# Reordering all five engines of a two-layer FFN, attention, FFN kernel, with other PSUM banks and other dummy matmuls

## Chip, cores and metric

The kernel runs on the 8 NeuronCores of one Trainium2 chip. The metric is device time in microseconds (us) of the slowest core, the median of several executions. Every core works on its own four samples and never talks to another core.

## What is computed

The input x is 32 sequences of 256 tokens with 128 channels. Three residual blocks follow one another, each on a layer-normalised x:

```python
x = x + 0.5 * ffn(layernorm(x))      # first FFN
x = x + attn(layernorm(x))           # attention
x = x + 0.5 * ffn(layernorm(x))      # second FFN, same weights

# ffn: two layers (128 -> 512 -> 128, ReLU between), each a "mole":
gates = softmax(x @ Rw)              # 3 experts per token
z  = einsum('bsd,edr->ebsr', x, A)   # rank 8 per expert
y  = x @ W + b + (1/8) * einsum('ebsr,erh->bsh', z * gates, Bm)

# attn: 16 heads, q and k of 16, v of 8 channels
qf, kf = taylor_exp(q), taylor_exp(k)          # [1, x/rrd, (x (x) x)/(rd*sqrt 2)]
A = tril(qf @ kf.T)                            # = 0.5 * (1 + q.k/4)^2 + 0.5
y = (A @ v) / (row sums of A) ; y @ Wo
```

## The kernel before, in words

Each core holds four samples of 256 tokens (two tiles of 128). All weights and activations are kept as a float16 high part plus a float16 low part, so a product is three matmuls: high by high, high by low, low by high. A high part is a copy that ScalarE makes out of PSUM (`xT_hi`, `h_hi`, `qk_hi`, `v_hi`, `yT_hi`), a low part the difference that VectorE takes of the same PSUM bank (`xT_lo`, `h_lo`, `qk_lo`, `v_lo`, `yT_lo`).

A sample passes, in a feed-forward block: `stats`, `mean_var` on VectorE; `rstd` on GpSimd; `norm` on VectorE (or, after `rstd_and_shift`, on ScalarE); `xT` on TensorE (two transposes); `hidden_hi`, `hidden_lo` for two halves k of the 512 hidden channels; `z1_hi`, `z1_lo` (27 columns: 24 adapter inputs and 3 gate logits); then `logits` (VectorE), `exps` (ScalarE), `gates` (VectorE, six small instructions), `zsT` (transposes on TensorE and a copy), `adapters1`, `h_hi`, `h_lo`, and the second layer `second_hi`, `second_lo` with its own gates, `zsT(2, s)`, `adapters2`, and the residual. Gates are worked out in rounds: round 0 serves layer 1 of samples 0 and 1, round 1 serves layer 2 of sample 0 and layer 1 of sample 2, and so on.

In attention a sample passes `xT`, `v`, `project_hi`/`project_lo` for q and k, `stack` (16 transposes for each of q and k in two halves of eight), eight pairs of `scores` (L528) that ScalarE squares into G (`square`, L500), a causal `mask` on GpSimd (L518), `head_sums`, `ytok`, `normalise`, `yT`, `output` and a residual.

There is no planner at run time: each engine's program is written out by hand, step by step, with explicit semaphore waits (`wait_ge`). The order of the calls in the blocks `block.gpsimd`, `block.vector`, `block.scalar` and `block.tensor` is the order in which the engine works. An instruction that waits holds up everything behind it on its engine. The eight PSUM banks are given out by the tables handed to `FeedForward` and `Attention`; a score pair uses the bank in the table and the next one. Before a bank is written again, its last reader must be done, and the waits of the TensorE program also see to that.

`warm_up` in the tensor block issues matmuls on a zeroed tile, whose result nobody reads. They fill places where TensorE would wait. Before, 21 of them stand in the program, 13 with 512 columns ahead of the first transpose and 8 with 256 columns inside the first layer of the first FFN.

Of the kernel before, what the change touches and what calls it, by code (L numbers as in the profile page):

```python
# [11 lines left out]
P = 128  # L12
# [13 lines left out]
WS = 4.0  # L26
# [27 lines left out]
class Norm:  # L54


    def __init__(self, nc, ctx, name, mem):
# [15 lines left out]
        self.xn_act = sem("xn_act")  # L73

# [35 lines left out]
    def gpsimd(self, e, ops):  # L110
# [12 lines left out]
        ops.rstd, ops.rstd_and_shift = rstd, rstd_and_shift  # L123
# [244 lines left out]
class Attention(Norm):  # L368


    def __init__(self, nc, ctx, name, mem, banks):
# [10 lines left out]
        self.hi_again_act = sem("hi_again_act")  # L382
        self.stack_ps = sem("stack_ps")
# [234 lines left out]
def program(nc, x, first, stack1, second, stack2, attention, out):  # L618
    with ExitStack() as ctx:
# [5 lines left out]
        def sem(name):  # L625
# [20 lines left out]
            for w in (m.awh, m.awl))  # L646
# [82 lines left out]
        def _(pool):  # L729
# [73 lines left out]
            a.mask(1, 6)  # L803
            pool.wait_ge(att.squares, 16)
# [19 lines left out]
            pool.wait_ge(ff2.variance, 2)  # L824
            f2.rstd(1)
# [5 lines left out]
            a.mask(3, 2)  # L831
            pool.wait_ge(att.squares, 28)
# [10 lines left out]
            f2.rstd(2)  # L843
# [8 lines left out]
        def _(dve):  # L852
# [17 lines left out]
            f1.mean_var(0)  # L870
            dve.wait_ge(ff1.rstd, 1)
            f1.norm(0)
            dve.wait_ge(x_in[1], 16)
            f1.stats(1)
            dve.wait_ge(w1_hi, 1)
            low_part(m.w1l[:, 0:256], m.w1h[:, 0:256], first_in[:, ZW + 0:ZW + 256], WS, w1_made)
            dve.wait_ge(ff1.stats, 2)
            f1.mean_var(1)
            dve.wait_ge(ff1.xT_hi, 1)
            f1.xT_lo(0)  # L880
            dve.tensor_scalar(m.arh[:, :], first_in[:, 0:ZW], WS * WS, None, ALU.mult).then_inc(ar_hi, 1)
            dve.wait_ge(ar_hi, 1)
            low_part(m.arl[:, :], m.arh[:, :], first_in[:, 0:ZW], WS * WS, ar_made)
            dve.wait_ge(w1_hi, 2)
            low_part(m.w1l[:, 256:512], m.w1h[:, 256:512], first_in[:, ZW + 256:ZW + 512], WS, w1_made)
            dve.wait_ge(ff1.rstd, 2)
            f1.norm(1)
            dve.wait_ge(b1_hi, 1)
            low_part(m.b1s[LOW, :], m.b1s[LOW, :], stack1_in[LOW, :], row_scale[LOW, 0:1], b1_made)
            dve.wait_ge(x_in[2], 16)  # L890
            f1.stats(2)
            dve.wait_ge(ff1.xT_hi, 2)
            f1.xT_lo(1)
            dve.wait_ge(ff1.stats, 3)
            f1.mean_var(2)
            dve.wait_ge(ff1.z1_ps, 2)
            f1.logits(0)
            dve.wait_ge(b2_hi, 1)
            low_part(m.b2s[LOW, :], m.b2s[LOW, :], stack2_in[LOW, :], row_scale[LOW, 1:2], b2_made)
            dve.wait_ge(ff1.exps, 1)  # L900
            f1.gates(0)
            low_part(m.w2l[:, :, :], m.w2h[:, :, :], second_in[:, :, :], WS, w2_made)
            dve.wait_ge(aw_hi, 1)
            low_part(m.awl[:, :], m.awh[:, :], aw_in[:, :], WS, aw_made)
            dve.wait_ge(ff1.xT_hi, 3)
            f1.xT_lo(2)
            dve.wait_ge(ff1.h_hi, 1)
# [943 lines left out]
```

## Time and profile before

| | us |
|---|---|
| median of 3 executions | 99.26 |
| lowest, highest | 99.22, 99.53 |
| the profiled execution's own time | 100.08 |
| span of its slowest core (core 5) | 98.4 |
| spans of the eight cores | 96.6 to 98.4 |
| busy: TensorE, VectorE, ScalarE, GpSimd | 87.3, 76.5, 66.5, 35.7 |

The span runs from the first to the last instruction of a core; the profiled execution's own time is 1.68 us longer than the span of its slowest core. PE is TensorE's matmuls, PEld its weight loads, DVE is VectorE, ACT is ScalarE, POOL is GpSimd. PEclk is the granted TensorE clock: 1.00 is 2.4 GHz, 0.50 is 1.2 GHz. In a timeline row stand the start, the duration, the engine, the line and the operands, and in brackets how long the engine stood idle ahead and for whom. Rows of the same kind are merged (x4). Matmuls are pipelined, so the time that one takes up on TensorE is the distance from its start to the next start, and not its duration.

### The profile page before, as it was taken

The page shows a single profiled execution, that of the slowest core. Times are in us where ns is not written, and L with a number is a line of the kernel's source. Part 1 is how long each engine was busy: PE and PEld are TensorE (multiplying, and loading weights), DVE is VectorE, ACT ScalarE, POOL GpSimd, SP SyncE. Part 2 cuts the span into 40 slices and gives each one's busy share as a digit, 9 for nine tenths or more (in the row PEclk, how much of TensorE's full clock was granted, in tenths as well). Part 3 has the DMA queues.
Part 4 walks back from the last instruction along what each step waited for, and adds up shares of the span by engine and source line. Part 5 has one row for each costly group of instructions (what it writes and reads, how often), then busy time and mean ns, then how long its engine had stood idle before and what let it go on. Part 6 is the DMA issues. An engine that isn't in the chain of part 4 may idle for free.

```text
span 98.4 us, 2776 instructions; the slowest of 8 cores (96.6 to 98.4 us)
## 1 busy us (share of the span) xinstructions
PE 87.3 (89%) x1117; PEld 64.9 (66%) x1117; DVE 76.5 (78%) x269; ACT 66.5 (68%) x130; POOL 35.7 (36%) x74
## 2 busy tenths in 40 slices
PE   4979839989989989899999999999999999999550
PEld 1336628977588775656688567666568997799420
DVE  4359989479959999996868426988978997986971
ACT  6943597522768799979989989899971423565230
POOL 4502370400402005787523773379950202000220
PEclk9999996699999999999999999999999999999998
DMA  2798000000000000000000000000000000000014
GB/s 62 111 280 260 1 3 7 0 0 0 0 0 13 0 0 0 7 0 0 0 7 0 0 7 0 0 10 0 0 7 0 0 7 0 0 0 0 7 54 160
DMA packets 1965, 2.46 MB, mean 25 GB/s; under 512 B 224, under 2 KB 1600, under 8 KB 1952
## 3 DMA queue, kind: packets, MB, share of 16 engines
q1 hardware_dynamic: 1952, 2.28, 8.2%
q8 instruction: 9, 0.15, 0.6%
q14 instruction: 4, 0.03, 0.1%
HBM read 1.76 MB, written 0.52 MB: 23 GB/s over the span
## 4 chain that ended last, share of the span: by engine, by line
PE 50%; DVE 30%; ACT 6%; DMA 5%; POOL 3%; issue 2%; SPq 1%
PE ps L528 26%; PE ps L302 14%; PE ps L562 6%; DMA first_in<-first 5%; DVE ff_hl L252 4%; DVE qk L436 2%; DVE att_bn L82 2%; DVE x_sb L257 2%; DVE ff_zs_sb L245 2%; PE ps L532 2%; DVE att_xn_sb L94 1%; PE ps L325 1%; PE ps L597 1%; DVE q_stack L443 1%; DVE k_stack L443 1%
## 5 line engine op out<-in xcount | busy, mean ns | idle before, releaser
L500 ACT ACTIVATE G<-ps 128x768 f32<-128x768 f32 x32 | 24.3, 823 | 1.1 <-PE ps L528 1.0
L518 POOL TENSOR_SCALAR_AFFINE_SELECT G<-G 128x512 f32<-128x512 f32 x32 | 20.2, 643 | 12.0 <-ACT G L500 11.5
L528 PE MATMUL ps<-G,vf 128*32 128x256 f32 (+1 forms) x256 | 12.9, 330 | 0.0
L278 ACT ACTIVATE ff_hh<-ps 128x512 f16<-128x512 f32 x16 | 8.9, 593 | 4.4 <-PE ps L302 4.3
L302 PE MATMUL ps<-w2h,ff_hh 128*128 128x155 f16 x64 | 11.3, 246 | 0.0
L252 DVE SCALAR_TENSOR_TENSOR ff_hl<-ps,ff_hh 128x512 f16<-128x512 f32 x16 | 10.5, 683 | 1.0 <-ACT ff_hh L278 0.9
L302 PE MATMUL ps<-w2l,ff_hh 128*128 128x155 f16 x64 | 11.2, 246 | 0.0
L528 PEld LDWEIGHTS ps<-G,vf 128*32 128x32 f32 x256 | 6.9, 109 | 4.6 <-issue 1.0
L562 PE MATMUL ps<-ident,qk 128*128 128x128 f16 x128 | 8.8, 220 | 0.3 <-ACT G L500 0.3
L293 POOL TENSOR_TENSOR x_sb<-x_sb,ff_y_sb 128x256 f32<-128x256 f32 x3 | 2.2, 723 | 19.0 <-ACT ff_y_sb L281 19.0
L528 PE MATMUL ps<-q_stack,k_stack 64*128 64x128 f16 (+1 forms) x128 | 8.7, 246 | 0.2
L302 PE MATMUL ps<-ff_xh,w1h 128*128 128x256 f16 x32 | 7.8, 273 | 0.8 <-DVE w1l L857 0.7
L562 PEld LDWEIGHTS ps<-ident,qk 128*128 128x128 f16 x128 | 7.4, 98 | 1.5 <-issue 0.8
L113 POOL TENSOR_TENSOR ff_rs<-ff_ve,neg_half 128x2 f32<-128x2 f32 x6 | 4.1, 695 | 10.7 <-DVE ff_ve L90 10.7
L272 ACT ACTIVATE ff_ex<-ff_lg 128x12 f32<-128x12 f32 (+1 forms) x9 | 1.9, 212 | 8.8 <-DVE ff_lg L221 8.6
L302 PE MATMUL ps<-ff_xh,w1l 128*128 128x256 f16 x32 | 7.8, 272 | 0.0
L1390 PE MATMUL ps<-warm 128*128 128x512 f16 (+1 forms) x21 | 6.7, 452 | 1.2 <-DVE warm L859 1.2
L302 PE MATMUL ps<-w2h,ff_hl 128*128 128x155 f16 x64 | 7.2, 238 | 0.0
L325 PE MATMUL ps<-ident,ff_zs_sb 128*96 128x128 f16 x32 | 4.0, 226 | 3.6 <-DVE ff_zs_sb L245 3.6
L302 PEld LDWEIGHTS ps<-w2h,ff_hh 128*128 128x128 f16 x64 | 6.7, 105 | 0.4 <-ACT ff_hh L278 0.2
L302 PEld LDWEIGHTS ps<-w2l,ff_hh 128*128 128x128 f16 x64 | 6.7, 105 | 0.1
L528 PEld LDWEIGHTS ps<-q_stack,k_stack 64*128 64x128 f16 x128 | 4.0, 94 | 3.9 <-issue 1.9
(130 smaller groups left out, 219.3 us busy)
## 6 DMA issues: line engine op xcount, KB each, us to landing
x_sb<-x SPq DMA_DIRECT2D x4, 128.0 KB, 3.5
out_x<-x_sb SPq DMA_DIRECT2D x4, 128.0 KB, 1.8
aw_in<-attention SPq DMA_DIRECT2D x1, 384.0 KB, 5.4
second_in<-second SPq DMA_DIRECT2D x1, 310.0 KB, 5.0
stack_in<-stack SPq DMA_DIRECT2D x1, 192.0 KB, 4.7
first_in<-first SPq DMA_DIRECT2D x1, 141.5 KB, 4.7
first_in<-first SPq DMA_DIRECT2D x1, 128.0 KB, 4.7
stack_in<-stack SPq DMA_DIRECT2D x1, 48.0 KB, 5.0
```

What stands on the lines that cost most here:

```text
L82: last = e.bn_stats(self.bn[:, s, t, :], self.x_tile(s, t))
L113: e.tensor_tensor(self.rs[:, s, :], self.ve[:, s, :], self.m.neg_half[:, :], ALU.pow).then_inc(self.rstd, 1)
L252: e.scalar_tensor_tensor(out=self.hl[:, s, cs, :], in0=self.hidden_bank(s, k), scalar=0.0, in1=self.hh[:, s, cs, :], op0=ALU.max, op1=ALU. ...
L278: e.activation(self.hh[:, s, 2 * k:2 * k + 2, :], self.hidden_bank(s, k), ACT.Relu).then_inc(self.h_hi, 1)
L293: e.tensor_tensor(xs, xs, self.y_sb[:, s, :], ALU.add).then_inc(self.done_pool, 1)
L302: return e.matmul(out, lhsT, rhs, start=start, stop=stop, skip_group_check=True)
L325: last = e.transpose(self.zsT_bank(layer, s)[:, t * P:(t + 1) * P], self.zs_sb[:, r, i, t, :, :].rearrange("p k c -> p (k c)"), m.ident16[ ...
L500: e.activation(m.G[:, k, :, 0:SW], self.score_banks(b, k), ACT.Square, bias=1.0, scale=0.25 / (WS * WS)).then_inc(self.squares, 1)
L518: e.affine_select(out=g, in_=g, compare_op=ALU.is_ge, fill=0.0, base=0, pattern=[[0, SP], [1, P]], channel_multiplier=-1).then_inc(self.ma ...
L528: return e.matmul(out, lhsT, rhs, start=start, stop=stop, skip_group_check=True, **kw)
L562: last = e.transpose(self.stack_bank(b, which, half)[:, n, t * P:(t + 1) * P], rows, m.ident16[:, :])
L1390: pe.matmul(m.ps[:, 7, 0:columns], warm[:, 0:P], warm[:, 0:columns], start=True, stop=True, skip_group_check=True)
```

## The change

Nothing that is computed changes. Four things do:

1. The order of the calls in the gpsimd, vector, scalar and tensor blocks, nearly everywhere. The order of the DMAs stays.
2. The PSUM bank tables.
3. Some steps are on another engine. From ScalarE to VectorE: three `v_full`, two `sums`. From VectorE to ScalarE: two `hi_again`, one attention `stack`, two `zsT` of the second FFN, and `norm(2)` of the second FFN, while `norm(0)` of attention goes the other way. From VectorE to GpSimd: one residual of the first FFN (with its `y_out` on ScalarE).
4. Dummy matmuls: `warm_up` gets a bank as argument. 25 stand in the program, the same 13 with 512 columns, and 12 instead of 8 with 256 columns. They stand in more places, four of them in the second layer of the first FFN (bank 4).

```diff
+        def norm(s):
+            for t in range(ST):
+                last = e.tensor_scalar(self.xn_sb[:, s, t, :], self.x_tile(s, t), self.mv[:, s, t, 0:1],
+                                       self.rs[:, s, t:t + 1], ALU.subtract, ALU.mult)
+            last.then_inc(self.xn_pool, 1)
...
             "scores": [
-                [2, 4, 6, 1, 1, 5, 5, 2],
-                [0, 6, 3, 3, 0, 3, 1, 3],
+                [3, 0, 3, 0, 4, 0, 3, 3],
+                [3, 5, 3, 5, 0, 0, 4, 4],
...
-            def warm_up(n, columns=2 * LEN):
+            def warm_up(n, bank, columns=2 * P):
                 for _ in range(n):
-                    pe.matmul(m.ps[:, 7, 0:columns], warm[:, 0:P], warm[:, 0:columns], start=True, stop=True, skip_group_check=True)
+                    pe.matmul(m.ps[:, bank, 0:columns], warm[:, 0:P], warm[:, 0:columns], start=True, stop=True, skip_group_check=True)
...
+            f1.second_lo(3, 0)
+            f1.second_hi(3, 1)
+            pe.wait_ge(att.stack_dve, 1)
+            pe.wait_ge(att.stack_act, 1)
+            a.scores(0, 0)
+            f1.second_lo(3, 1)
+            pe.wait_ge(att.stack_act, 2)
+            a.scores(0, 1)
```

(The GpSimd `norm` and a GpSimd `hi_again` are defined and never called.) The lines of the changed kernel are numbered up to 13 higher than those before.

The first place is VectorE in the first FFN, from the low part of the second half of W1 (`w1l`) to the first two instructions of `gates(0)`. `b1s`, `b2s` are the adapters' low parts, L82/L83 and L87/L88 the statistics, `ff_xl` the low part of a transposed sample, `ff_mx` and `ff_lg` the `logits`. Before:

```order
L857 SCALAR_TENSOR_TENSOR w1l<-first_in,w1h 128x256
L94 TENSOR_SCALAR ff_xn_sb<-x_sb,ff_mv,ff_rs 128x128 x2
L857 SCALAR_TENSOR_TENSOR b1s<-stack_in,row_scale,b1s 32x512
L82 BN_STATS ff_bn<-x_sb 128x6 x2
L212 TENSOR_TENSOR ff_xl<-ps,ff_xh 128x256
L87 BN_AGGR ff_mv<-ff_bn 128x2 x2
L90 TENSOR_SCALAR ff_ve<-ff_mv 128x2
L217 TENSOR_REDUCE ff_mx<-ps 128x4
L221 TENSOR_TENSOR ff_lg<-ps,ff_mx 128x12
L857 SCALAR_TENSOR_TENSOR b2s<-stack_in,row_scale,b2s 32x128
L230 TENSOR_REDUCE ff_sm<-ff_ex 128x4
L233 TENSOR_TENSOR ff_ze<-ps,ff_ex 128x48 x2
```

and now:

```order
L870 SCALAR_TENSOR_TENSOR w1l<-first_in,w1h 128x256
L870 SCALAR_TENSOR_TENSOR arl<-first_in,arh 128x27
L219 TENSOR_TENSOR ff_xl<-ps,ff_xh 128x256 x2
L224 TENSOR_REDUCE ff_mx<-ps 128x4
L228 TENSOR_TENSOR ff_lg<-ps,ff_mx 128x12
L83 BN_STATS ff_bn<-x_sb 128x6 x2
L88 BN_AGGR ff_mv<-ff_bn 128x2 x2
L91 TENSOR_SCALAR ff_ve<-ff_mv 128x2
L83 BN_STATS ff_bn<-x_sb 128x6 x2
L237 TENSOR_REDUCE ff_sm<-ff_ex 128x4
L240 TENSOR_TENSOR ff_ze<-ps,ff_ex 128x48 x2
```

`b1s` and `b2s` now stand behind the gates, the statistics of sample 2 behind the logits, and those of sample 3 have come ahead of the gates.

The second place is TensorE at the first attention scores (`ps<-q_stack,k_stack`, four matmuls in two rows). `ff_zs_sb` are the gates' transposes `zsT`, `b2s,ff_zsT` is `adapters2`, `ff_hh`/`ff_hl` are the second layer of the first FFN, `awh,axh` is `project_hi` of sample 1. Before:

```order
L325 MATMUL ps<-ident,ff_zs_sb 96x128 x2
L302 MATMUL ps<-b2s,ff_zsT 128x128 x2
L325 MATMUL ps<-ident,ff_zs_sb 96x128 x2
L528 MATMUL ps<-awh,axh 128x256
L528 MATMUL ps<-awl,axh 128x256
L528 MATMUL ps<-awh,axh 128x256
L528 MATMUL ps<-awl,axh 128x256
L528 MATMUL ps<-awh,axl 128x256 x2
L302 MATMUL ps<-b2s,ff_zsT 128x128 x2
L528 MATMUL ps<-q_stack,k_stack 128x256 x2
L528 MATMUL ps<-q_stack,k_stack 128x128 x2
```

and now:

```order
L309 MATMUL ps<-w2h,ff_hh 128x155
L309 MATMUL ps<-w2l,ff_hh 128x155
L539 MATMUL ps<-q_stack,k_stack 128x256 x2
L539 MATMUL ps<-q_stack,k_stack 128x128 x2
L309 MATMUL ps<-w2h,ff_hl 128x155 x4
L539 MATMUL ps<-q_stack,k_stack 128x256 x2
L539 MATMUL ps<-q_stack,k_stack 128x128 x2
L543 MATMUL ps<-ident,att_xn_sb 128x128 x2
L539 MATMUL ps<-q_stack,k_stack 128x256 x2
L539 MATMUL ps<-q_stack,k_stack 128x128 x2
L573 MATMUL ps<-ident,qk 128x128 x8
```

The first scores now stand ahead of the last `second_lo` of the first FFN, of both `adapters2` of samples 2 and 3, of attention's `xT(1)`, of the fourth `stack` of sample 0, and of the projections of sample 1. `v(1)` comes much later still.

## Rows read from the trace of the kernel before

**Rows 1.** Cores: span and mean granted clock of each core

```profile
core 1: 97.1 us, clock 0.990
...
core 4: 97.8 us, clock 0.985
core 5: 98.4 us, clock 0.978
```

**Rows 2.** Windows of core 5: busy PE, PEld, DVE, ACT, POOL, then PEclk

```profile
15.20:19.05 3.85, 3.85 (x31) 3.62 (x30) 2.97 (x9) 2.40 (x6) 1.20 (x3) 0.56 0.02 4
...
37.39:72.75 35.36, 34.72 (x559) 23.75 (x559) 27.50 (x74) 32.83 (x56) 22.85 (x36) 1.00 0.01 2
```

**Rows 3.** Timeline of core 5, TensorE: start, duration, operands, count

```profile
13.34 0.40 PE L325 MATMUL ps<-ident,ff_zs_sb 128*96 128x128 f16 x4 [1.30 <-DVE ff_zs_sb L245]
...
20.59 0.38 PE L306 MATMUL ps<-ident,ff_xn_sb 128*128 128x128 f32 x2
20.81 0.27 PE L302 MATMUL ps<-ff_xh,w1h 128*128 128x256 f16 x1
...
21.25 0.38 PE L302 MATMUL ps<-ff_xl,w1h 128*128 128x256 f16 x2
22.01 0.42 PE L325 MATMUL ps<-ident,ff_zs_sb 128*96 128x128 f16 x4 [0.38 <-DVE ff_zs_sb L245]
...
29.34 0.24 PE L302 MATMUL ps<-w2h,ff_hh 128*128 128x155 f16 x1
...
29.89 0.27 PE L528 MATMUL ps<-awh,axh 128*128 128x256 f16 x1
...
37.39 0.34 PE L528 MATMUL ps<-q_stack,k_stack 64*128 64x256 f16 x4
...
60.60 1.07 PE L562 MATMUL ps<-ident,qk 128*128 128x128 f16 x16
61.50 0.22 PE L528 MATMUL ps<-awh,yh 128*128 128x128 f16 x1
```

**Rows 4.** Timeline of core 1, TensorE: the same steps

```profile
13.20 0.40 PE L325 MATMUL ps<-ident,ff_zs_sb 128*96 128x128 f16 x4 [1.30 <-DVE ff_zs_sb L245]
...
20.78 0.42 PE L325 MATMUL ps<-ident,ff_zs_sb 128*96 128x128 f16 x4 [0.37 <-DVE ff_zs_sb L245]
...
36.16 0.34 PE L528 MATMUL ps<-q_stack,k_stack 64*128 64x256 f16 x4
```

**Rows 5.** Timeline of core 5, VectorE

```profile
9.19 0.74 DVE L857 SCALAR_TENSOR_TENSOR b1s<-stack_in,row_scale,b1s 32x512 f16<-32x512 f32 x1
9.97 0.49 DVE L82 BATCH_NORM_STATS2 ff_bn<-x_sb 128x6 f32<-128x128 f32 x2
...
11.49 0.34 DVE L857 SCALAR_TENSOR_TENSOR b2s<-stack_in,row_scale,b2s 32x128 f16<-32x128 f32 x1
11.87 0.17 DVE L230 TENSOR_REDUCE ff_sm<-ff_ex 128x4 f32<-128x12 f32 x1
...
13.12 0.80 DVE L857 SCALAR_TENSOR_TENSOR w2l<-second_in,w2h 128x620 f16<-128x620 f32 x1
...
42.66 1.02 DVE L94 TENSOR_SCALAR att_xn_sb<-x_sb,att_mv,att_rs 128x128 f32<-128x128 f32 x2
...
44.96 0.59 DVE L94 TENSOR_SCALAR att_xn_sb<-x_sb,att_mv,att_rs 128x128 f32<-128x128 f32 x2
```

**Rows 6.** Timeline of core 5, GpSimd, at the first of those two norms

```profile
42.95 0.64 POOL L518 TENSOR_SCALAR_AFFINE_SELECT G<-G 128x512 f32<-128x512 f32 x1 [0.33 <-ACT G L500]
```

**Rows 7.** Timeline of core 5, ScalarE: a q/k copy, a stack copy, two squares

```profile
31.38 0.63 ACT L486 ACTIVATE qk<-qk 128x512 f16<-128x512 f16 x1
...
35.77 1.03 ACT L489 ACTIVATE k_stack<-ps 128x1024 f16<-128x1024 f16 x1
...
37.84 0.82 ACT L500 ACTIVATE G<-ps 128x768 f32<-128x768 f32 x1
...
51.12 0.81 ACT L500 ACTIVATE G<-ps 128x768 f32<-128x768 f32 x1 [0.38 <-PE ps L528]
```

More of the change, by code:

```diff
@@ L882, in _ @@
[L882 to L889, printed above, removed]
+            dve.wait_ge(ff1.xT_hi, 2)
+            f1.xT_lo(1)
@@ L890, in _ @@
+            dve.wait_ge(ff1.z1_ps, 2)
+            f1.logits(0)
             dve.wait_ge(x_in[2], 16)
             f1.stats(2)
-            dve.wait_ge(ff1.xT_hi, 2)
-            f1.xT_lo(1)
             dve.wait_ge(ff1.stats, 3)
             f1.mean_var(2)
[L896 to L899, printed above, removed]
+            dve.wait_ge(x_in[3], 16)
+            f1.stats(3)
@@ L916, in _ @@
             f1.h_lo(1, 0)
+            dve.wait_ge(ff1.h_hi, 4)
+            f1.h_lo(1, 1)
+            low_part(m.b2s[LOW, :], m.b2s[LOW, :], stack2_in[LOW, :], row_scale[LOW, 1:2], b2_made)
             dve.wait_ge(ff1.z2_ps, 1)
             f1.logits(1)
+            dve.wait_ge(ff1.xT_hi, 4)
+            f1.xT_lo(3)
             dve.wait_ge(ff1.exps, 2)
             f1.gates(1)
-            f1.h_lo(1, 1)
-            dve.wait_ge(ff1.zsT_ps, 3)
-            f1.zsT(2, 0)
-            dve.wait_ge(ff1.xT_hi, 4)
-            f1.xT_lo(3)
+            dve.wait_ge(ff1.z2_ps, 2)
+            f1.logits(2)
+            dve.wait_ge(ff1.exps, 3)
+            f1.gates(2)
             dve.wait_ge(ff1.y_ps, 1)
@@ L1036, in _ @@
+            a.v_full(2)
+            a.hi_again(3, 0)
+            dve.wait_ge(att.v_full, 3)
+            a.v_lo(2)
+            dve.wait_ge(att.v_hi, 4)
+            a.v_full(3)
+            dve.wait_ge(att.v_full, 4)
+            a.v_lo(3)
+            dve.wait_ge(att.qk_hi, 8)
+            a.qk_lo(3, 1)
+            a.residual(0)
+            dve.wait_ge(att.sums_ps, 10)
+            a.sums(2, 0)
+            dve.wait_ge(att.done, 1)
+            f2.stats(0)
             dve.wait_ge(att.stack_ps, 14)
@@ new lines, in _ @@
+            f1.zsT(2, 2)
+            pe.wait_ge(att.sums, 1)
+            a.stack(1, 0, 0)
+            pe.wait_ge(att.squares, 6)
+            a.stack(1, 0, 1)
+            pe.wait_ge(ff1.zsT_act, 6)
+            f1.adapters2(2)
+            pe.wait_ge(att.hi_again, 1)
+            a.stack(1, 1, 0)
+            pe.wait_ge(att.squares, 7)
+            a.scores(0, 7)
+            pe.wait_ge(att.stack_dve, 3)
+            a.stack(1, 1, 1)
+            pe.wait_ge(att.masked, 6)
+            a.head_sums(0, 2)
@@ L1740, in _ @@
+            pe.wait_ge(ff2.h_hi, 3)
+            f2.second_hi(1, 0, opens=True)
             f2.hidden_lo(2, 0)
-            f2.zsT(1, 1)
-            pe.wait_ge(ff2.xn, 4)
+            pe.wait_ge(ff2.h_lo, 3)
+            f2.second_lo(1, 0)
+            pe.wait_ge(ff2.xn, 3)
             f2.xT(3)
-            pe.wait_ge(ff2.zsT_act, 1)
-            f2.adapters1(1, 0)
-            f2.adapters1(1, 1)
+            f2.hidden_hi(2, 1)
+            pe.wait_ge(ff2.h_hi, 4)
+            f2.second_hi(1, 1)
```

902 lines of the change are left out of this document (440 added, 462 removed), and 4 rows, old and new, of the table att.

## Prediction

> **What bounds the kernel now.** I read the cores first, since the slowest one is the time. Core 5 takes 98.4 us and has the lowest mean clock, core 4 takes 97.8, core 1 97.1 [rows 1]. The windows show why core 5 is last: from 15.20 to 19.05 us it was granted 0.56, mostly the lower level of 1.2 GHz, with TensorE busy throughout [rows 2]. Its timeline says what TensorE did before the clock fell: it had stood idle 1.30 us for the first gates [rows 3]. Core 1 stood idle the same 1.30 us there [rows 4], and its mean clock is 0.990. So that wait brings the fall on some cores only. Its cost: from the first gates' transposes (`zsT`) to the second ones core 5 needs 22.01 - 13.34 = 8.67 us [rows 3], core 1 20.78 - 13.20 = 7.58 us [rows 4]. The fall costs **1.1 us**, and without it core 5 would have ended at 97.3.
>
> From the first scores to the end of the squares (37.39 to 72.75 us) TensorE is busy 34.72 of 35.36 us and ScalarE 32.83 [rows 2]. That stretch is full. What can still be won lies ahead of it: core 5 starts its first scores at 37.39, core 1 at 36.16 [rows 3, 4], and after them core 5 has 98.4 - 37.39 = 61.0 us, core 1 97.1 - 36.16 = 60.9 [rows 1, 3, 4]. So I ask when the changed kernel reaches its first scores, and what it then still has to do.
>
> **Sizes on TensorE**, from start to next start [rows 3]: a `hidden_hi` half takes 21.25 - 20.81 = 0.44 us (four matmuls), so `hidden_lo` and `adapters1`, with two, take 0.22 each, and a `project_hi` with its `project_lo`, six such matmuls, 0.66. `xT` takes 0.22, `second_hi` 29.89 - 29.34 = 0.55, `second_lo` half of it, 0.27. A `stack` half takes (61.50 - 60.60) / 2 = 0.45, that is 0.056 per 128 columns: `v` (six) 0.34, `zsT` (two) and `adapters2` (two) 0.11 each. `z1`, six narrow ones, I estimate at 0.15.
>
> **Step 1, the first gates.** On VectorE two things leave the path ahead of `gates(0)`: `b1s` with 9.97 - 9.19 = 0.78 us, and `b2s`, from 11.49 to 11.87, 0.38 us. `stats(3)` comes in, and stands where `b2s` stood, between logits and gates; at 0.4 (two such instructions took 0.49 with their tails) it cancels `b2s` [rows 5]. `norm(1)` comes ahead of the second `w1l`, and `mean_var(1)` moves into idle time before the first weights arrive. Another 0.35 us or so leaves the path there. On the other side z1 of sample 1 now follows directly on `xT_lo(1)`, a wait of about 0.3 us that had no idle time before. Sum: -0.78 + 0 - 0.35 + 0.3 = **-0.8 us**. `zsT` starts at 13.34 - 0.8 = 12.5 on core 5. The bounds are 0 (the new wait is longer, 0.8 more) and -1.1 (it costs nothing). I take -0.8, since all but the wait are rows.
>
> **Step 2, dummy matmuls and clock.** Four more of 0.11 us (256 columns) are 0.44 us of TensorE. All but the last four stand where TensorE waits anyway for first data or for the gates, and those four in waits of the second layer; cost nothing there, at worst 0.44. The idle time ahead of the first gates shrinks, since most of `hidden` has been put behind z1: three `hidden_hi`, four `hidden_lo` and four dummies (3 x 0.44 + 4 x 0.22 + 4 x 0.11 = 2.6 us) now follow z1. Logits and gates take VectorE about 3.0 us from there (11.87 to 13.12 is the gates' 1.25 alone [rows 5]), so 0.4 to 0.5 us of idle time is left of 1.30. So I expect no idle stretch of 1.30 us and **no fall of the clock** on any core before the end: 1.1 us on a core that had it, nothing on the others.
>
> **Step 3, up to the first scores.** Before the second gates, the changed kernel has done two more `hidden_hi` of sample 3, its z1 and `second_lo(1, 1)`: 0.88 + 0.15 + 0.27 = 1.3 us more. From its first `zsT` it has 7.1 us of TensorE work up to the second ones (2 `xT`, 4 `hidden_hi`, 1 `hidden_lo`, 2 `z1`, 4 `adapters1`, 4 `second_hi`, 4 `second_lo`, 2 `zsT`), against 5.8 before. Before, 7.58 - 5.8 = 1.8 us were waits on core 1. Between 0 and 1.8 I take half, 0.9, as there is more work to put between: 12.5 + 7.1 + 0.9 = 20.5. Core 1 before stood at 20.78, or 20.92 on core 5's start. By work done that is a lead of 0.4 + 1.3 = 1.7 us.
>
> From there to the first scores TensorE had 12.1 us of work before, in 36.16 - 20.78 = 15.4 us, 79% [rows 4]. Now 8.4 us are left, as much is put behind the scores. At the same 79% that takes 10.7 us: scores at **31.2**. VectorE can make it later: `norm(0)` of attention now runs on VectorE while GpSimd does a residual. Two norms took 1.02 us at 42.66 with a mask on GpSimd, and 0.59 at 44.96 [rows 5, 6]: +0.4, half of which I count on the path, scores at **31.4**. The Trainium skill (GPSIMD Engine Reference, Specifications) says that GpSimd's SBUF interfaces are shared with VectorE, with contention for VectorE instructions in a two-port mode or with two SBUF inputs. By that rule, with which the two norms agree, the residual that moves to GpSimd could cost as much again wherever it meets such an instruction; the sum would be up to 0.4 us later.
>
> **Step 4, what was put behind.** After its first scores the changed kernel has still to do: `second_lo(3, 1)` 0.27, `xT(1)` 0.22, `v(1)` 0.34, the fourth `stack` 0.45, a projection 0.66, two `zsT` and two `adapters2` 0.44. Together **2.4 us**, in a stretch in which TensorE is full, so it counts whole.
>
> **Step 5, ScalarE in attention.** It gets two `hi_again` (0.63 each) and a `stack` copy (1.03), and loses three `v_full` and two `sums`, copies of 256 columns that I estimate at 0.3 from the square's 0.82 for 768 [rows 7]: 2.3 - 1.5 = +0.8 us. It also begins earlier than TensorE's work: first square at 31.4 to 31.7 instead of 37.84 [rows 7], with five small copies (`xT_hi(1)`, `exps(3)`, `qk_hi(1, 0)`, a `zsT`, a `y_out`), an estimated 1.5 us, put behind it. 37.84 - 31.7 - 1.5 - 0.8 = 3.8 us of lead, more than TensorE's 37.39 - 31.4 - 2.4 = 3.6 on the same core. TensorE still decides.
>
> **Sum.** End on core 5 = 31.4 + 2.4 + 61.0 = **94.8 us**. From its undisturbed 97.3 that is -2.5. The slowest core without a fall was core 4 with 97.8, so the slowest is now 97.8 - 2.5 = 95.3, and the profiled execution's time 95.3 + 1.68 = 97.0. The median of the runs (99.26) is below the profiled 100.08; it agrees with a slowest span of 97.8 and that overhead (99.48) better than with 98.4. So I take the 2.5 off the median and not the 3.1: 99.26 - 2.5 = 96.8, and say **96.7 us**, a tenth less, since 0.64 us of the attention stage are TensorE's waits and ScalarE's lead is a little the larger.
>
> **Rivals.**
> A, forecast: the lead of 2.5 is carried to the end, 95.3 to 97.8. For it: full TensorE after the scores, and a tail with the same steps in the same order (one `zsT` pair swapped). Chance 0.62.
> B: in attention the 2.4 us of TensorE and the 2.1 of ScalarE do not overlap but wait in turn, and two thirds of the lead goes: 99.26 - 0.8 = 98.4, from 97.8 to 98.9. For it: both engines are over 90% busy there. Against it: TensorE runs nearly without idle time with a like order. Chance 0.20.
> C: the chain of VectorE in the first FFN is as long as before, since the wait for z1 eats step 1 and `done`, `norm`, `h_lo` take turns. Only the fall goes, and the median has hardly any: 99.0 to 99.5. Chance 0.07.
> D, slower: banks. Score pairs of sample 0 now use banks 3, 0, 3, 0, 4, 0, 3, 3, where before they rotated over five. A pair may start only when the square of the one two before has read its bank. Where ScalarE waits for a pair, it stands 0.38 us [rows 7]. The median comes out slower once more than 2.5 / 0.38 = 7 squares of the 32 wait so that did not before. With ten of the 16 of samples 0 and 1 it is 96.7 + 3.8 = 100.5. Against it: other ScalarE work stands between those squares. Chance 0.09.
> The rest, 0.02, is a gain beyond 95.3.
>
> **How the numbers follow.** About 0.3% is what a measurement of this kernel can tell from no change (the three runs lie 0.3% apart). Faster by more: A, B and the rest, 0.84. Same: C, 0.07. Slower: D, 0.09. The range takes A and B whole: low end 95.3 (step 1 at -1.1, no waits in step 3, no contention: 96.7 - 0.3 - 0.9 - 0.2), high end 98.9; outside are C, D and a sliver.
>
> **What would show it.** The first `zsT` at about 12.5 on core 5 and no granted clock under 1.00 between 10 and 90 us on any core (steps 1, 2). The second `zsT` near 20.5 (step 3). First scores between 31 and 32, and 63.4 us from them to the end (step 4). ScalarE no more idle between the first and last square than before (step 5). First scores after 34 would prove C; first scores on time but over 64.5 us to the end, B or D, told apart by ScalarE's idle time ahead of squares.

## The result, and the profile after

The changed kernel takes 98.22 us (median of 4 executions, 97.84 to 98.68), the kernel before 99.4 in the same comparison (99.22 to 99.92). The ratio is 0.9869, with a 95% interval of 0.9839 to 0.9899: 1.2 to 1.3 us faster. The prediction said 96.7 us, in a range from 95.3 to 98.9. The time lies inside the range only because the range took in rival B; it lies outside the forecast's own 95.3 to 97.8. The gain is a little under half of the 2.6 us forecast, and where the text says how the lead would be carried, it is wrong.

The cores of the profiled execution (98.15 us, 1.75 more than its slowest span):

```profile
core 1: 96.2 us, clock 0.991
...
core 4: 95.5 us, clock 0.985
core 5: 96.2 us, clock 0.993
...
core 7: 96.4 us, clock 0.981
```

Before, core 5 took 98.4, core 4 97.8 and core 1 97.1 [rows 1]. Each execution lists the span of every core, and their median over all executions is the sharper number, called the middle span below: 97.3 before (136 spans of 17 executions, timed with the first experiments), 96.15 after (32 spans). So a middle core gained **1.15 us** where 2.5 was forecast. Some kernels below had one execution in a second, slower state of the chip, which is left out of their ratios and middle spans.

TensorE on core 7, the checkpoints of the prediction and all its waits over 0.3 us from the first scores to the tail's first:

```profile
11.96 0.40 PE L332 MATMUL ps<-ident,ff_zs_sb 128*96 128x128 f16 x4 [0.44 <-DVE ff_zs_sb L252]
...
20.29 0.42 PE L332 MATMUL ps<-ident,ff_zs_sb 128*96 128x128 f16 x4
...
31.13 0.34 PE L539 MATMUL ps<-q_stack,k_stack 64*128 64x256 f16 x4
...
37.63 0.34 PE L539 MATMUL ps<-q_stack,k_stack 64*128 64x256 f16 x4 [0.33 <-DVE qk L444]
...
43.95 0.44 PE L543 MATMUL ps<-ident,att_xn_sb 128*128 128x128 f32 x2 [0.93 <-DVE att_xn_sb L95]
...
66.24 0.44 PE L539 MATMUL ps<-ident,YT 128*128 128x128 f32 x2 [0.73 <-DVE YT L460]
...
90.83 0.42 PE L332 MATMUL ps<-ident,ff_zs_sb 128*96 128x128 f16 x4 [1.11 <-DVE ff_zs_sb L252]
```

First gates, second gates and first scores stand near where they were expected (12.5, 20.5, 31.4), the first gates half a microsecond earlier. Behind the scores are two waits that the kernel before hardly had: 0.93 us ahead of `xT(2)`, where it waited 0.20, and 0.73 ahead of `ytok(2)`, where it did not wait. All eight cores show both within 0.01 us.

The same kernel in windows, cut at the first gates, second gates, first scores, `ytok(3)`, the start of the last `second_lo`, and the end (busy PE, PEld, DVE, ACT, POOL, then PEclk):

```profile
11.96:20.29 8.33, 7.92 (x96) 6.78 (x96) 8.07 (x24) 5.48 (x13) 3.37 (x9) 1.00 0.01 3
20.29:31.13 10.84, 10.01 (x118) 8.11 (x118) 9.72 (x33) 8.25 (x18) 2.10 (x3) 1.00 0.01 2
31.13:73.68 42.55, 40.47 (x640) 28.24 (x639) 34.16 (x104) 36.89 (x62) 24.34 (x38) 1.00 0.01 2
73.68:89.28 15.60, 15.56 (x196) 14.30 (x195) 13.20 (x53) 8.65 (x21) 1.47 (x3) 1.00 0.00 1
89.28:96.40 7.12, 1.97 (x19) 1.04 (x16) 3.85 (x17) 1.36 (x4) 1.44 (x2) 0.75 0.23 76
```

And the kernel before, core 5, with its last three windows cut at the same steps:

```profile
37.39:75.19 37.80, 37.16 (x603) 25.47 (x602) 29.64 (x86) 33.80 (x58) 23.49 (x37) 1.00 0.01 2
75.19:91.62 16.43, 16.23 (x200) 14.86 (x199) 13.96 (x55) 7.17 (x17) 1.38 (x2) 1.00 0.00 1
91.62:98.40 6.78, 1.94 (x19) 1.02 (x16) 3.85 (x17) 1.36 (x4) 1.44 (x2) 0.93 0.24 80
```

From first scores to end the changed kernel needs 65.27 us, the one before 61.01: 4.26 more, and 2.4 was forecast. The windows say what the rest is. TensorE has 40.47 - 37.16 = 3.31 us more work up to `ytok(3)`, and 16.23 - 15.56 = 0.67 less in the next window: 2.64, near the forecast 2.4. Its **idle time up to `ytok(3)` went from 0.64 to 2.08 us**, and in the next window from 0.20 to 0.04: 1.28 more. The last window is 7.12 us against 6.78, but that is the choice of cores and not the change: from the same step to the end the eight cores take 6.7 to 7.2 us in either kernel, 6.93 in the mean before and 6.95 after. Over all eight cores the way from first scores to the end takes 61.16 us in the mean before and 65.10 after: 3.94 more, and that is 2.64 of work and 1.28 of idle time.

What stands behind the two waits. VectorE on core 7:

```profile
40.76 0.48 DVE L83 BATCH_NORM_STATS2 att_bn<-x_sb 128x6 f32<-128x128 f32 x2 [0.36 <-POOL x_sb L300]
...
42.55 1.34 DVE L95 TENSOR_SCALAR att_xn_sb<-x_sb,att_mv,att_rs 128x128 f32<-128x128 f32 x2 [0.23 <-POOL att_rs L114]
...
64.38 1.47 DVE L95 TENSOR_SCALAR ff_xn_sb<-x_sb,ff_mv,ff_rs 128x128 f32<-128x128 f32 x2 [0.67 <-POOL ff_rs L114]
65.77 0.41 DVE L460 COPY YT<-ps 128x256 f32<-128x256 f32 x1
```

GpSimd on core 7 at the same places:

```profile
40.00 0.73 POOL L300 TENSOR_TENSOR x_sb<-x_sb,ff_y_sb 128x256 f32<-128x256 f32 x1
...
42.49 2.09 POOL L526 TENSOR_SCALAR_AFFINE_SELECT G<-G 128x512 f32<-128x512 f32 x3
...
64.44 2.04 POOL L526 TENSOR_SCALAR_AFFINE_SELECT G<-G 128x512 f32<-128x512 f32 x3
```

Look at the two rows of L95, each a norm of one sample in two instructions. They take 1.34 and 1.47 us while GpSimd runs three masks in a row; the same row took 0.59 where GpSimd was quiet [rows 5]. The first of them begins late as well, since `stats(2)` wait for the residual that the change gave to GpSimd. The second stands ahead of the copy YT, which is `sums(2, 1)`, and TensorE's `ytok(2)` waits for that copy and not for the norm. In the kernel before the order was the other way round. Its norm met masks as well (1.02 us), but the copy stood ahead of it, and TensorE did not wait:

```profile
67.75 0.42 DVE L452 COPY YT<-ps 128x256 f32<-128x256 f32 x1 [0.43 <-PE ps L528]
68.09 1.02 DVE L94 TENSOR_SCALAR ff_xn_sb<-x_sb,ff_mv,ff_rs 128x128 f32<-128x128 f32 x2
```

### The profile page after: what moved, and what is told of

The parts are those of the page before. It is cut to its first block, busy times and chain, and to the rows that moved or that the text cites. A ratio compares the mean times of both kernels' runs of the same rounds, so it can differ in the third digit from the quotient of the medians.

```text
span 96.4 us, 2788 instructions; the slowest of 8 cores (95.5 to 96.4 us)
## 1 busy us (share of the span) xinstructions
PE 85.0 (88%) x1121; PEld 63.6 (66%) x1121; DVE 77.4 (80%) x268; ACT 68.3 (71%) x131; POOL 37.7 (39%) x75
## 4 chain that ended last, share of the span: by engine, by line
PE 48%; DVE 31%; ACT 8%; POOL 4%; DMA 4%; issue 2%; SPq 0%
PE ps L539 22%; PE ps L309 16%; ACT G L508 5%; DVE ff_hl L259 4%; PE ps L573 4%; DMA x_sb<-x 4%; DVE ff_xn_sb L95 3%; DVE att_xn_sb L95 2%; DVE ff_zs_sb L252 2%; PE ps L313 2%; PE ps L543 2%; DVE ff_zg L248 2%; DVE ff_zs_sb L249 2%; POOL att_rs L114 1%; PE ps L332 1%
## 5 line engine op out<-in xcount | busy, mean ns | idle before, releaser
L309 PE MATMUL ps<-w2h,ff_hh 128*128 128x155 f16 x64 | 10.2, 231 | 0.0
L309 PE MATMUL ps<-w2l,ff_hh 128*128 128x155 f16 x64 | 10.2, 231 | 0.0
L1403 PE MATMUL ps<-warm 128*128 128x512 f16 (+1 forms) x25 | 7.3, 393 | 1.2 <-DVE warm L872 1.2
L300 POOL TENSOR_TENSOR x_sb<-x_sb,ff_y_sb 128x256 f32<-128x256 f32 x4 | 2.9, 726 | 11.1 <-ACT ff_y_sb L288 11.1
L114 POOL TENSOR_TENSOR att_rs<-att_ve,neg_half 128x2 f32<-128x2 f32 x4 | 2.8, 700 | 10.4 <-DVE att_ve L91 10.4
L114 POOL TENSOR_TENSOR ff_rs<-ff_ve,neg_half 128x2 f32<-128x2 f32 x5 | 3.5, 702 | 8.2 <-DVE ff_ve L91 8.2
L309 PEld LDWEIGHTS ps<-w2h,ff_hh 128*128 128x128 f16 x64 | 6.2, 97 | 0.4 <-DVE ff_hl L259 0.2
L444 DVE TENSOR_TENSOR qk<-ps,qk 128x512 f16<-128x512 f32 x8 | 5.4, 686 | 1.3 <-ACT qk L491 1.3
L309 PEld LDWEIGHTS ps<-w2l,ff_hh 128*128 128x128 f16 x64 | 6.2, 97 | 0.1
```

The source lines that it names most:

```text
L114: e.tensor_tensor(self.rs[:, s, :], self.ve[:, s, :], self.m.neg_half[:, :], ALU.pow).then_inc(self.rstd, 1)
L300: e.tensor_tensor(xs, xs, self.y_sb[:, s, :], ALU.add).then_inc(self.done_pool, 1)
L309: return e.matmul(out, lhsT, rhs, start=start, stop=stop, skip_group_check=True)
L444: e.tensor_tensor(m.qk[:, :, which, :, 1 + which, :], self.qk_bank(b, which), m.qk[:, :, which, :, 0, :], ALU.subtract).then_inc(self.qk_l ...
L1403: pe.matmul(m.ps[:, bank, 0:columns], warm[:, 0:P], warm[:, 0:columns], start=True, stop=True, skip_group_check=True)
```

## Experiments

The theory after the comparison (theory 1) is that the lost time is TensorE's two new waits. They come from two edits within the change (norm ahead of sums; a residual on GpSimd) and from GpSimd's masks, which stretch VectorE's norms. The main rival is D of the prediction: score banks, with ScalarE as the engine that has no slack. The middle span of the changed kernel, 96.15, comes from its own comparison; it was not timed again beside the experiments. The kernel before was, each time, at 97.3, 97.3 and 97.4, so a tenth of a microsecond between experiments says nothing.

### One order on VectorE undone

```diff
-            dve.wait_ge(ff2.rstd, 1)
-            f2.norm(0)
             dve.wait_ge(att.sums_ps, 12)
             a.sums(2, 1)
+            dve.wait_ge(ff2.rstd, 1)
+            f2.norm(0)
```

> Changed kernel with one swap on VectorE: the copy sums(2, 1) stands ahead of norm(0) of the second FFN. Theory 1 (VectorE norms stand in TensorE's way): TensorE's wait of 0.73 us ahead of ytok(2) goes, norm(0) starts about 0.4 us later and nobody waits for it; the end comes 0.5 to 0.7 us earlier, ratio to the kernel before 0.980 to 0.982 against 0.987. Rival (score banks, ScalarE): ScalarE has no slack, its idle time ahead of squares stays at 2.1 us, TensorE waits for squares instead, the end moves by less than 0.2 us.

Measured: 97.8 us, ratio 0.9825 (0.9794 to 0.9855), middle span 95.75, 0.4 less. The wait ahead of `ytok(2)` is gone. TensorE's next wait on core 7, and the norm:

```profile
68.22 0.44 PE L608 MATMUL ps<-ident,yn 128*128 128x128 f32 x2 [0.27 <-DVE yn L468]
```

```profile
64.98 0.91 DVE L95 TENSOR_SCALAR ff_xn_sb<-x_sb,ff_mv,ff_rs 128x128 f32<-128x128 f32 x2
```

Of 0.73 us, 0.27 come back as a new wait ahead of `yT(2)`, and 0.46 is left, about the gain of the middle span and a little less than the 0.5 to 0.7 expected. ScalarE's idle time ahead of squares fell from 2.1 to 1.7 us. A part of what the change brought was lost by this one order.

### GpSimd's masks held back for VectorE's norms

```diff
+            pool.wait_ge(att.xn, 3)
             pool.wait_ge(att.squares, 9)
             a.mask(1, 0)
...
+            pool.wait_ge(ff2.xn, 1)
             pool.wait_ge(att.squares, 25)
             a.mask(3, 0)
...
+            pool.wait_ge(ff2.xn, 2)
             pool.wait_ge(att.squares, 28)
             a.mask(3, 3)
```

> Changed kernel in which GpSimd waits with three masks until a norm of VectorE is through: mask(1, 0) for norm(2) of attention, mask(3, 0) and mask(3, 3) for norm(0) and norm(1) of the second FFN. Theory 1 with contention (GpSimd's masks stretch VectorE's norms): the three norms of 1.34, 1.47 and 1.18 us take 0.59 each, the wait ahead of xT(2) falls from 0.93 to about 0.2, the one ahead of ytok(2) from 0.73 to under 0.1, the end comes 1.0 to 1.5 us earlier, ratio 0.971 to 0.977. Rival 1 (norms are long for another reason): they keep their lengths, nothing moves. Rival 2 (score banks): the norms get short, but ScalarE's idle time ahead of squares stays at 2.1 us and the end moves by under 0.3 us. Rival 3: masks that come 0.7 us later make head_sums wait, and the gain is lost there.

Measured: 97.54 us, ratio 0.9799 (0.9768 to 0.9831), middle span 95.4, 0.75 less. The norms on VectorE, core 7:

```profile
42.34 0.60 DVE L95 TENSOR_SCALAR att_xn_sb<-x_sb,att_mv,att_rs 128x128 f32<-128x128 f32 x2 [0.23 <-POOL att_rs L114]
...
63.43 0.60 DVE L95 TENSOR_SCALAR ff_xn_sb<-x_sb,ff_mv,ff_rs 128x128 f32<-128x128 f32 x2 [0.67 <-POOL ff_rs L114]
...
66.79 0.59 DVE L95 TENSOR_SCALAR ff_xn_sb<-x_sb,ff_mv,ff_rs 128x128 f32<-128x128 f32 x2
```

TensorE, all waits over 0.1 us behind the scores but the one of `scores(0, 6)`:

```profile
43.00 0.44 PE L543 MATMUL ps<-ident,att_xn_sb 128*128 128x128 f32 x2 [0.20 <-DVE att_xn_sb L95]
...
68.14 0.86 PE L539 MATMUL ps<-G,vf 128*32 128x256 f32 x16 [0.72 <-POOL G L526]
```

1.34, 1.47 and 1.18 us became 0.60, 0.60 and 0.59: the contention is shown, by a kernel whose only edit is three waits on GpSimd. Both waits of TensorE went as expected. The gain is 0.75 us and not 1.0 to 1.5, since rival 3 came true at one of the three places: `mask(3, 3)` came too late and `head_sums(3, 1)` waits 0.72 us. The Trainium skill (GPSIMD Engine Reference, Specifications) says that GpSimd shares its SBUF interfaces with VectorE, with contention for VectorE instructions in a two-port mode or with two SBUF inputs. The trace agrees that there is contention. The norms have one tensor as input, in SBUF, so it would be the first of the two conditions; no run here shows in which mode they ran.

### GpSimd's residual held back in the tail

```diff
+            pool.wait_ge(ff2.zs, 4)
             pool.wait_ge(ff2.y_read, 1)
             f2.residual(0)
```

> Changed kernel in which GpSimd holds the last FFN's residual(0) back until gates(3) are made. If GpSimd's access to SBUF stretches VectorE's last gates instruction (0.81 us at 89.97, where the same shape takes 0.26 at 36.72), that one takes 0.26, the wait ahead of the last-but-one zsT falls from 1.11 to about 0.55 us, and the end comes 0.5 us earlier, ratio about 0.982. Rival: VectorE's instruction is long because of its PSUM or ScalarE neighbours: it stays 0.81 and the end stays, ratio 0.987.

Measured: 97.66 us, ratio 0.9809 (0.9779 to 0.9838), middle span 95.65, 0.5 less. In the changed kernel VectorE's last gates instruction overlapped the residual:

```profile
89.94 0.72 POOL L300 TENSOR_TENSOR x_sb<-x_sb,ff_y_sb 128x256 f32<-128x256 f32 x1 [9.22 <-ACT ff_y_sb L288]
```

```profile
89.97 0.81 DVE L252 TENSOR_TENSOR ff_zs_sb<-ff_zg,ff_zs_sb 128x96 f16<-128x96 f32 x1
```

With the residual held back, VectorE and then TensorE on core 7:

```profile
89.61 0.26 DVE L252 TENSOR_TENSOR ff_zs_sb<-ff_zg,ff_zs_sb 128x96 f16<-128x96 f32 x1
```

```profile
89.92 0.42 PE L332 MATMUL ps<-ident,ff_zs_sb 128*96 128x128 f16 x4 [0.56 <-DVE ff_zs_sb L252]
```

0.81 us became 0.26 and the wait 1.11 became 0.56: 0.55 us, and the middle span gives 0.5 of it. This instruction has two inputs in SBUF, the second of the two conditions named above. The kernel before had the same row, so this one is no part of the change; it is a gain that lay in both.

### The same edit in the kernel before

> Kernel before, with one edit: residual(0) of the last FFN on GpSimd held back until gates(3) are made. The same contention stands there (0.81 us for VectorE's last gates instruction), so the same gain is expected as in the changed kernel: 0.5 us, ratio 0.994 to 0.996. Rival: the tail of the kernel before is bound by the chain of gates(4) or by the output transfers, and the gain is under 0.2 us: 0.998 to 1.000.

Measured: 99.05 us, ratio 0.9942 (0.9922 to 0.9961), middle span 96.9 against 97.4 of the kernel before beside it. The gain is the same 0.5 us.

### The residual back on VectorE

```diff
 # gpsimd
-            pool.wait_ge(ff1.y_read, 2)
-            f1.residual(2)
 # scalar
-            act.wait_ge(ff1.y_ps, 3)
-            f1.y_out(2)
 # vector
             a.stack(1, 0, 0)
+            dve.wait_ge(ff1.y_ps, 3)
+            f1.residual(2)
             dve.wait_ge(att.stack_ps, 7)
             a.stack(1, 1, 0)
-            dve.wait_ge(ff1.done_pool, 2)
+            dve.wait_ge(ff1.done, 2)
```

(The later waits for `ff1.done` count one more.)

> Changed kernel with one part of the change undone: residual(2) of the first FFN is VectorE's again, y_out(2) leaves ScalarE and residual(2) GpSimd. Theory 1: stats(2) no longer wait 0.36 us for GpSimd, rstd(2) comes about 0.4 us earlier, so norm(2) does and TensorE's wait of 0.93 us ahead of xT(2) falls to 0.4 to 0.6; the end comes 0.3 to 0.5 us earlier, ratio 0.982 to 0.984. Rival: VectorE's 0.41 us for the residual delay the stacks, and TensorE waits for stack(1, 1) what it gains: ratio 0.986 to 0.989.

Measured: 97.63 us, ratio 0.9799 (0.9757 to 0.9842), middle span 95.6, 0.55 less. VectorE on core 7:

```profile
39.48 0.41 DVE L264 SCALAR_TENSOR_TENSOR x_sb<-ps,x_sb 128x256 f32<-128x256 f32 x1
...
42.51 0.92 DVE L95 TENSOR_SCALAR att_xn_sb<-x_sb,att_mv,att_rs 128x128 f32<-128x128 f32 x2 [0.23 <-POOL att_rs L114]
```

GpSimd's next masks there:

```profile
42.66 2.09 POOL L526 TENSOR_SCALAR_AFFINE_SELECT G<-G 128x512 f32<-128x512 f32 x3 [0.19 <-ACT G L508]
```

TensorE:

```profile
43.49 0.44 PE L543 MATMUL ps<-ident,att_xn_sb 128*128 128x128 f32 x2 [0.29 <-DVE att_xn_sb L95]
```

The wait fell from 0.93 to 0.29, more than expected. The residual costs VectorE 0.41 us in a place where it had stood idle (0.44 and 0.32 us around the stacks), and the norm now begins 0.15 us ahead of the masks, where in the changed kernel it began 0.06 behind them: 0.92 us instead of 1.34. So giving this residual to GpSimd, which looks like relief for VectorE, cost 0.55 us.

### Three mends together

The first edit, the tail edit, and of the mask edits only the one for `norm(2)`, since the other two together cost what they bring (`mask(3, 0)` was never held back alone, nor was `mask(1, 0)` before this).

> Changed kernel with three mends together: sums(2, 1) ahead of norm(0) of the second FFN on VectorE, mask(1, 0) held back until norm(2) of attention is through, residual(0) of the last FFN held back until gates(3) are made. Theory 1: TensorE's waits are on the path one for one, so the single gains add (0.4 to 0.6, 0.7 and 0.5 us): the end comes 1.6 to 1.8 us before the changed kernel's, ratio 0.968 to 0.971; waits over 0.3 us between first scores and the tail: none but the 0.33 ahead of scores(0, 6). Rival (score banks, ScalarE full): the second and third gain cancel in part since ScalarE has no slack; under 1.2 us together, ratio over 0.974, and ScalarE's idle time ahead of squares stays at 1.7 us or more.

Measured: 96.62 us, ratio 0.9697 (0.9655 to 0.9739), middle span 94.5: 1.65 less than the changed kernel. The expected gains add, of which 0.4 and 0.5 us had been measured alone. Waits behind the scores, up to the tail's first, are 0.34 (`scores(0, 6)`), 0.19 (`xT(2)`) and 0.27 (`yT(2)`), 0.80 in all against 0.64 in the kernel before. ScalarE's idle time ahead of squares is 1.7 us, as the rival had it, and yet the gains add: that number did not tell the theories apart. What does is that none of TensorE's waits over 0.1 us behind the scores ends with a square, and that the time follows TensorE's waits almost one for one. Without the tail edit's 0.5 us, two mends give back 1.15 of the 1.35 us by which the middle span missed the forecast.

### Four and five mends

Four: also the residual on VectorE. Five: also `residual(1)` of GpSimd behind `norm(0)` of attention, with `h_lo(2, 1)` ahead of `stats(1)`.

> The kernel with three mends, and residual(2) of the first FFN back on VectorE as well (without y_out(2) on ScalarE and residual(2) on GpSimd). If TensorE's wait ahead of xT(2), 0.19 us with three mends, is now set by the stacks and not by the norm, there is nothing more to win: within 0.3% of it, ratio 0.967 to 0.971. If the earlier norm(2) and ScalarE's 0.4 us count: 0.2 to 0.3 us earlier, ratio 0.966.

> The kernel with four mends, and in addition residual(1) of the first FFN on GpSimd held back until norm(0) of attention is through, with h_lo(2, 1) ahead of stats(1) on VectorE. Contention theory: norm(0) of attention takes 0.59 us instead of 1.00, TensorE's wait of 0.46 us ahead of the first xT of attention goes, first scores 0.3 to 0.4 us earlier, and the end with them: ratio 0.962 to 0.965. Rival: stats(1) and mean_var(1) come later and TensorE waits for xT(1) or xT_lo(0) instead: ratio as with four mends.

Measured: four 96.78 us, ratio 0.9705 (0.9682 to 0.9727); five 96.44 us, 0.9673 (0.9652 to 0.9693); the middle span is 94.2 with both, 0.3 less than with three. With four the ratio is that of three, as expected if nothing was left to win, while the middle span says 0.3 us; the two do not agree, and whether the fourth mend brings anything stays open. In the kernel with five, `norm(0)` is short and the wait of 0.46 us ahead of the first attention `xT` is gone:

```profile
24.28 0.60 DVE L95 TENSOR_SCALAR att_xn_sb<-x_sb,att_mv,att_rs 128x128 f32<-128x128 f32 x2 [0.23 <-POOL att_rs L114]
...
25.72 0.48 DVE L83 BATCH_NORM_STATS2 att_bn<-x_sb 128x6 f32<-128x128 f32 x2 [0.24 <-POOL x_sb L300]
```

But from the first gates to the first scores it needs 19.07 us on core 7 (11.93 to 31.00), against 19.17 in the changed kernel. The contention was there, and removing it bought 0.1 us. The second row says why: GpSimd's residual is late now, and `stats(1)` wait 0.24 us for it, so VectorE's queue behind the norm is hardly further on than before. The expectation of 0.3 to 0.4 fell, and the rival, that `stats(1)` come later, holds. Both kernels beat the changed one and the one before; the three intervals overlap, and which is the fastest is not settled.

### What the clock's fall was worth

Kernel before, ten more dummy matmuls in the wait for the first gates:

```diff
             f1.hidden_lo(1, 0)
+            warm_up(10, 2 * P)
             pe.wait_ge(pads, 6)
             pe.wait_ge(ff1.zs, 1)
             f1.zsT(1, 0)
```

> Kernel before, with ten more dummy matmuls of 256 columns (10 x 0.11 us) in TensorE's wait of 1.30 us for the first gates, nothing else. Theory: the idle stretch brings the clock's fall, so no core shows a granted clock under 1.00 from 10 to 90 us and the first gates still come when they came; where a core with a fall sets the time of most runs the median drops by up to 1.1 us (ratio 0.989), where it does so in few runs the ratio is 0.997 to 1.000. Rival: the dummies delay the first zsT by 0.1 us or more and the falls stay: ratio 1.000 to 1.002.

Measured: 99.36 us, ratio 0.9983 (0.9965 to 1.0). TensorE's idle time there is 0.21 instead of 1.30 us, the first gates are not later, and no core shows a granted clock under 1.00 from 7 to 90 us. Of 96 spans none reaches 98.0; of the 136 of the kernel before beside it, 6 do (up to 98.5). The mean clocks say how often it falls. Before, 27 of the 136 spans have a mean clock under 0.980; they last 97.8 us in the mean and the other 109 last 97.1. With the dummies 4 of 96 are under 0.980, and these are short (96.8 to 97.0). Only one such span was profiled, so that the other 26 had the same fall is an inference. By it the falls are not rare, about one span in five, and cost 0.7 to 1.1 us each. Still the median of the executions has only 0.2 us of them, by the interval 0 to 0.35, since without a fall another core takes the slowest one's place: the slowest core lasts 97.8 us in the median before and 97.6 with the dummies.

### Without dummy matmuls

Changed kernel without the four in the second layer's waits, and without all twelve behind the first `xT`.

> Changed kernel without the four dummy matmuls in the second layer's waits (bank 4). Theory: they cost nothing and give nothing; every core's span as in the changed kernel (96.0 to 96.3 in the middle), ratio 0.986 to 0.989. Rival 1: their idle time brings falls of the clock between 17 and 30 us on some cores, about 1 us each: ratio 0.990 to 0.996. Rival 2: the dummies delay TensorE by 0.1 us each: ratio 0.983 to 0.985.

> Changed kernel without the twelve dummy matmuls of 256 columns behind the first xT (both those of the kernel before and the added ones). TensorE has idle stretches of 0.3 to 1.0 us ahead of the first hidden_hi, the first gates and adapters, and the second layer's first waits. Theory: dummies cost no time, and keep the clock; without them some cores show a granted clock under 1.00 between 7 and 25 us and end about 1 us later there; ratio 0.990 to 0.997. Rival: without them no core's clock falls, TensorE gains up to 0.3 us where a dummy stood in the way: ratio 0.984 to 0.987.

Measured: without the four 98.32 us, ratio 0.987 (0.9852 to 0.9889), middle span 96.25. They do nothing, as the theory said. Without all twelve 99.21 us, ratio 0.9949 (0.9916 to 0.9982), 0.8% slower than the changed kernel. The middle span however is 96.2, as with them, the profiled execution shows 1.00 on all cores from 7 to 90 us although TensorE stood idle 0.88 to 1.04 us for the first gates, and of 72 spans the longest is 97.3. What is longer is the time outside the slowest span: 2.5 us in the middle, against 1.7. Neither theory said that, and the cause stays open; that the ratio lies in the first theory's range is luck, since the fall that it named is not there.

### An earlier first gate

```diff
             dve.wait_ge(ff1.stats, 3)
             f1.mean_var(2)
-            dve.wait_ge(x_in[3], 16)
-            f1.stats(3)
             dve.wait_ge(ff1.exps, 1)
             f1.gates(0)
...
             low_part(m.w2l[:, :, :], m.w2h[:, :, :], second_in[:, :, :], WS, w2_made)
+            dve.wait_ge(x_in[3], 16)
+            f1.stats(3)
+            dve.wait_ge(ff1.stats, 4)
+            f1.mean_var(3)
```

> Changed kernel in which stats(3) and mean_var(3) of the first FFN go behind the low part of w2, out of VectorE's path ahead of the first gates. First zsT 0.40 us earlier, at 4.0 instead of 4.4 us behind the start of stats(2), with no idle time ahead of it. If a lead at the first gates is carried to the end (the sum of the prediction), the end comes 0.3 to 0.4 us earlier, ratio 0.983. Rival: xT(3) or the h_lo parts of sample 0 are late by the 0.9 us that VectorE now spends behind w2l, and the second zsT comes no earlier: ratio 0.987 or above.

Measured: 98.43 us, ratio 0.9867 (0.9828 to 0.9905), middle span 96.2. No gain, as the rival said. The window of core 7 from its first to its second gates:

```profile
11.41:20.19 8.78, 8.10 (x96) 6.72 (x96) 8.48 (x26) 5.55 (x13) 2.69 (x9) 1.00 0.01 3
```

The first gates come 0.55 us earlier (11.41 against 11.96) and the second ones 0.10. VectorE is busy 8.48 of 8.78 us here, and 8.07 of 8.33 in the changed kernel. In the kernel before, core 1, it was 6.21 of 7.58:

```profile
13.20:20.78 7.58, 6.54 (x77) 5.34 (x77) 6.21 (x21) 5.09 (x13) 2.15 (x6) 1.00 0.01 3
```

In both kernels TensorE's second `zsT` starts within 0.1 us of the end of VectorE's last gates instruction, and over the whole window VectorE is idle for 0.3 us or less. So VectorE now decides when the second gates come. What is taken out of its way ahead of the first gates, the low parts of b1 and b2 included, only moves behind them and stays ahead of the second ones.

## Why the prediction was wrong

**Step 1**, the first gates: -0.8 us forecast, 0 to -1.1 as bounds. Over the seven cores without a fall they moved from 12.94 us in the mean to 11.87 over all eight: -1.1. The size is at its far bound, but not for the bound's reason: the wait for z1 does cost what was forecast (VectorE stands idle 0.31 us for it), so the other terms together gave 0.3 more. **Step 2**: the idle time is 0.44 us on seven cores, as forecast, but 1.05 on core 5; no core falls below 1.00 from 7 to 90 us. That is as forecast, and one execution of eight cores is thin support for it, since of the eight cores before, with 1.30 us each, only one fell. Keeping the fall out of the gain to be expected of the median was right too; it was worth 0.2 us there.

**Step 3**: from first to second gates 8.33 us, forecast 8.0; from there to the scores 10.84, forecast 10.9. The totals are right, the terms are not, and they agree by luck. Up to the second gates the forecast had 7.1 us of work and 0.9 of waits; the window has 7.92 and 0.41. Behind them it took TensorE's share of work as 79%; the windows have 14.18 of 15.38 us before (92%, core 1) and 10.01 of 10.84 after (92%), so the work was put too low in both kernels and the ratio hid it:

```profile
20.78:36.16 15.38, 14.18 (x168) 11.29 (x168) 13.78 (x52) 10.73 (x24) 1.90 (x4) 1.00 0.01 2
```

I halved TensorE's waits since more work would stand between. The experiment with `stats(3)` shows that the length of this stretch is VectorE's work in it, 8.07 us, and that an earlier first gate is not carried on.

**Step 4** has two sentences. The work put behind the scores, 2.4 us counted whole, is nearly right: 2.64. That 63.4 us follow from first scores to the end **is the step that failed**: 65.3 on core 7, 64.9 on core 1, 65.1 in the mean. It rested on the rows of a full stretch before [rows 2] and took for granted that a new order would be as full, so new waits of TensorE were put at nothing. It had 1.28 us more of TensorE's idle time (1.44 more up to `ytok(3)`), at two places that the new order shows when each is followed on VectorE: what stands ahead of `sums(2, 1)`, and who makes the x that `stats(2)` read. I had written down the contention (1.02 against 0.59 us, [rows 5, 6]) and used it for one norm ahead of the scores, where removing it brought 0.1 us. I did not ask which other norms it would meet. It met the two whose results, or whose place in the queue, TensorE waited for.

**Step 5**: that TensorE and not ScalarE decides in attention is right. ScalarE's work was put too low: from first scores to `ytok(3)` ScalarE is busy 36.89 us after and 33.80 before, 3.1 more, where 0.8 + 1.5 = 2.3 were counted. That it would be no more idle ahead of squares did not hold either, as said under the rivals.

**Rivals.** What happened is nearest to B in its time (98.2; B gave 97.8 to 98.9), not in its mechanism: TensorE and ScalarE did not wait in turn, VectorE came between. D, the banks, had a test by ScalarE's idle time ahead of squares; it rose from 1.1 to 2.1 us, and would have been read as D. The experiments show that 0.4 us of the rise go with TensorE's waits, and that the rest did not keep the gains from adding. One wait that stems from the new banks was seen, the 0.33 us ahead of `scores(0, 6)`, whose bank `qk_lo(1, 1)` must have read. No run removed it.

**Sum.** On the middle span -2.5 was forecast and -1.15 measured, so 1.35 are missing. In the profiled executions, over the mean of the eight cores, the first gates came 0.3 earlier than forecast, the way from there to the scores took 0.27 more (19.17 against 18.9), and the way from the scores to the end 1.54 more (65.10 - 61.16 = 3.94 against 2.4), of which 1.28 are idle time of TensorE. -0.3 + 0.27 + 1.54 = 1.5, of the same size as what is missing.

## What to carry to other kernels

A lead that TensorE has at one place is worth something only if the engines that feed it have it too. For each result that TensorE will wait for behind that place, read what stands ahead of it on its own engine in the new order, and give every instruction there its stretched time if GpSimd works beside it. Work given to GpSimd costs VectorE time twice over, once if VectorE's next step needs the result and again while GpSimd's accesses stretch VectorE's instructions; a semaphore wait that lets the short VectorE instruction go first cost nothing where GpSimd's result was not due (`mask(1, 0)` and the tail's residual). Where it was due, it gave back most of the gain: 0.72 us at `mask(3, 3)`, and all but 0.1 at `residual(1)`.

## What was not expected of the hardware

- VectorE's norm of two 128x128 tiles (SBUF to SBUF, float32) takes 0.59 to 0.60 us alone and up to 1.47 beside GpSimd's masks, an instruction with two inputs in SBUF 0.81 instead of 0.26. That it could be more than double was not expected; 1.02 was the worst that the rows before gave.
- Twelve dummy matmuls less left the middle span as it was (96.2), and the time outside the slowest span was 2.5 us and not 1.7. The cause is open.
- Eight cores stood idle for the same 1.30 us, and the granted clock fell on one of them only. With 0.88 to 1.05 us of idle time at that place, no core fell in the profiled executions.
